# Order of the output projection, the logits and the slots in the groups of a fused decoder layer

**Profile.** The page is one execution under the profiler, slowest core; times in us unless marked ns, Lnnn a source line. Parts: engine busy times, 40 slices in busy tenths (PEclk is TensorE's granted clock), DMA queues, the critical chain, the costliest instruction groups (busy, mean ns, idle before and its releaser), DMA issues.

```text
span 739.0 us, 13490 instructions
## 1 busy us (share of the span) xinstructions
PE 603.9 (82%) x3148; PEld 310.8 (42%) x3149; DVE 491.2 (66%) x1381; ACT 327.7 (44%) x739; POOL 350.5 (47%) x433
## 2 busy tenths in 40 slices
PE   2897888879999899999999952199999999999910
PEld 0675334523244343535353432045555555555500
DVE  4677224771766859695878665177777777777796
ACT  3853644215566666666566331033333333333330
POOL 5865633331534677577758256223333333333353
PEclk9998986656999999999999995599999999999975
DMA  9802000067000101010101012633333333333397
GB/s 318 296 6 18 0 1 0 1 203 227 1 1 6 46 13 59 5 57 0 58 0 59 15 43 94 156 70 89 87 90 80 90 89 91 85 86 98 90 383 265
DMA packets 93219, 62.37 MB, mean 84 GB/s; under 512 B 68186, under 2 KB 78558, under 8 KB 93056
## 3 DMA queue, kind: packets, MB, share of 16 engines
q1 hardware_dynamic: 85168, 44.04, 22.0%
q0 software_dynamic: 6864, 16.86, 6.7%
q10 hardware_dynamic: 1152, 1.06, 0.6%
HBM read 27.97 MB, written 25.56 MB: 72 GB/s over the span
## 4 chain that ended last, share of the span: by engine, by line
PE 55%; DVE 14%; ACT 8%; issue 8%; DMA 6%; SPq 5%; POOL 2%; ACTq 1%; DVEq 0%; POOLq 0%
PE bank L1037 5%; PE bank L866 4%; PE bank L1163 4%; PE bank L1160 4%; PE bank L1161 4%; PE bank L891 3%; PE bank L855 3%; PE bank L1017 2%; PE bank L1172 2%; PE bank L1158 2%; PE bank L1019 2%; SPq L379 2%; PE bank L909 2%; DVE X L1639 2%; ACT STG L618 2%
## 5 line engine op out<-in xcount | busy, mean ns | idle before, releaser
L588 POOL DMA_INDIRECT y_rows<-AR x79 | 77.0, 974 | 163.5 <-ACT AR L815 160.1
L491 POOL TENSOR_TENSOR W<-STG,W 128x512 f16<-128x512 f32 (+1 forms) x48 | 56.2, 1171 | 104.9 <-ACT W L620 103.4
L804 ACT ACTIVATE AR<-AR 128x256 f32<-128x256 f32 x79 | 32.9, 417 | 157.0 <-DVE AR L1585 157.0
L548 POOL DMA_INDIRECT xs_rows<-AR,SLOT x64 | 63.4, 991 | 27.6 <-issue 18.0
L1410 DVE RECIPROCAL AR<-bank 128x512 f32<-128x512 f32 x16 | 53.7, 3354 | 34.1 <-PE bank L1037 34.1
L1585 DVE TENSOR_SCALAR AR<-bank 128x256 f32<-128x256 f32 x79 | 33.6, 425 | 49.2 <-PE bank L1163 47.8
L720 ACT ACTIVATE AR<-bank 128x512 f32<-128x512 f32 (+1 forms) x80 | 47.5, 594 | 39.3 <-PE bank L1023 39.2
L1160 PE MATMUL bank<-W,AR 128*128 x158 | 60.5, 383 | 0.0
L1161 PE MATMUL bank<-W,AR 128*128 x158 | 60.4, 382 | 0.0
L1396 DVE TENSOR_REDUCE MX<-bank 128x4 f32<-128x308 f32 x128 | 55.3, 474 | 3.4
L1601 DVE TENSOR_TENSOR AR<-bank,AR 128x256 f16<-128x256 f32 x79 | 33.5, 425 | 23.9 <-ACT AR L808 23.6
(11 more groups left out here) (229 smaller groups left out, 1420.8 us busy)
## 6 DMA issues: line engine op xcount, KB each, us to landing
W<-in_wexp SPq DMA_DIRECT2D x16, 768.0 KB, 5.0
W<-y_rows SPq DMA_DIRECT2D x8, 1024.0 KB, 14.2
X<-in_x SPq DMA_DIRECT2D x4, 1024.0 KB, 11.9
out<-X SPq DMA_DIRECT2D x8, 512.0 KB, 8.3
CST<-in_cst SPq DMA_DIRECT2D x1, 1309.0 KB, 8.4
AR<-xs_rows SPq DMA_TRANSPOSE x79, 2.7
AR<-xs_rows SPq DMA_DIRECT2D x79, 1.0 KB, 1.7
y_rows<-AR POOLq DMA_INDIRECT x79, 2.4
```

Source lines behind the costliest of these rows:

```text
L491: pool.tensor_tensor(w[:, 1], STG[:, q], w[:, 0], ALU.subtract).then_inc(s["w_split"], 1)
L548: pool.indirect_dma_start(xs_rows, bass.IndirectOffsetOnAxis(ap=SLOT[:, par, k, j:j + 1], axis=0), RB[:, par, j, :], None, bounds_check=XS ...
L588: pool.indirect_dma_start(y_rows, bass.IndirectOffsetOnAxis(ap=NIX[:, k:k + 1], axis=0), CY[:, k, :], None, bounds_check=TOPK * NTOK - 1, ...
```

**Timings so far.**

| | us |
|---|---|
| median of 3 runs | 739.7 (739.55 to 741.86) |
| the profiled execution | 740.91 |
| its span in the profile | 739.0 |
| PE busy | 603.9 (82%) |
| DVE busy | 491.2 (66%) |
| POOL busy | 350.5 (47%) |
| ACT busy | 327.7 (44%) |

**Task.**

```python
# cross attention, q = layernorm(x), k = v = ctx
attn = softmax(einsum('bhqd,bhkd->bhqk', qh * SCALE, kh))
out = einsum('bhqk,bhkd->bhqd', attn, vh) ...
x = x + out @ wo.T + bo
# router of the experts, xt = layernorm(x)
logits = xt @ Wg.T + bg
top_vals, top_idx = top_k(logits, 2)
rw = softmax(top_vals)
# ... the experts' outputs, weighted by rw, are added to x
```

**Modification.** In the TensorE body the output projection of group g - 1 goes ahead of the logits of group g - 2, and the product with the values of half 0 ahead of the prefix matmuls. In the VectorE body the addition and the statistics go ahead of the logits and top-2, and the slots go behind the reciprocal and product of half 0. The lists of ScalarE and GpSimd are as they were.

```diff
--- before.py
+++ after.py
@@ -1080,18 +1080,18 @@
                 if attn:
                     for c in range(NCH):
                         s2_scores(g, par, bp, 0, c)
+                if out:
+                    s2_out(g - 1)
                 if log:
                     if not nxt:
                         pe.wait_ge(s["run_s"], 5 * (g - 2))
                     s3_logits(g - 2)
-                if out:
-                    s2_out(g - 1)
                 if nxt:
                     s1_turn(g + 1)
+                if attn:
+                    s2_pv(g, b, 0)
                 if log:
                     s3_prefix(g - 2)
-                if attn:
-                    s2_pv(g, b, 0)
                 if nxt:
                     s1_q(g + 1)
                 if attn:
@@ -1489,15 +1489,15 @@
                 dve.tensor_copy(SLOT[:, par], SLF[:, :, :]).then_inc(s["slot_r"], 1)
 
             def body(g, b, par, b1=None, out=True, log=True, attn=True, nxt=True):
-                if log:
-                    s3_logits(g - 2, par, b - 1)
                 if out:
                     s2_x2(g - 1)
                     s3_stats(g - 1)
                 if log:
-                    s3_slots(g - 2, par)
+                    s3_logits(g - 2, par, b - 1)
                 if attn:
                     s2_attn(g, 0)
+                if log:
+                    s3_slots(g - 2, par)
                 if nxt:
                     s1_ql(g + 1, 1 - par)
                     s1_max(g + 1)
```

**Forecast.** No engine was taken as full: two chains ending almost together, VectorE's list and one through ScalarE, set the next group's maxima. Sum: 739.7 + 5 x 4.85 = 764 us, range 756 to 769.

**Effect.** New time over old: 1.0348, so slower.

The changed kernel takes 766.0 us (median of 8 runs, 763.1 to 769.9), the kernel before 740.2 us (8 runs, 739.5 to 741.9). The ratio is 1.0348, 95% interval 1.0323 to 1.0373: 25.8 us slower. The profiled execution of the changed kernel took 762.3 us, with a span of 760.6 us.

What follows compares the result with a forecast made beforehand.

Steps and rivals of the forecast that it cites:

- The delay and its size: In groups 2 to 6, difference, exponential, splits, root and query evacuation come 4.9 us later; counted as 5 x 4.85 us.
- No slack from the exponential to the query evacuation: ScalarE's chain from the small exponential through splits, root wait and normalisation to the query evacuation at 286.48 has no slack.
- VectorE's list grows by about 2 us and hides: VectorE's own list, with slots behind the first reciprocal and product, grows about 2 us, hidden under the later ScalarE chain.
- The last two of the groups with logits, counted at nothing: In the last two groups with logits, the old work is hidden behind the projections, so no time was added.
- The other side, that the delay would be absorbed (731 us): ScalarE's delay absorbed, additions carry their 1.7 us through: 5 x 1.7 = 8.5 us, 731 us; chance of faster 0.05.

**Why the prediction was right in its time, and where it missed.**

**Main cause.** In the changed kernel VectorE computes the logits, and with them the difference of the two largest, only after the addition and the statistics. ScalarE reads that difference in a small exponential at the head of its fixed list, and three weight conversions, the evacuation of the transposes, the third normalisation and the query evacuation stand behind it. It waited 33.8 us in five groups instead of 10.5, and the five groups became 196.8 us long instead of 173.9. Delaying only that subtraction in the old kernel, with no large piece moved, gave 770.6 us; the whole change gives 766.0 and the old kernel 740.2. Of the 25.8 us between them the five groups hold 23.0.

**The delay and its size: right.** Forecast was 4.85 us in each of five groups; measured are 4.6 (23.0 in all). The exponential's wait grew from 2.10 to 6.78 us in the group read.

**No slack from the exponential to the query evacuation: right.** The distance is 12.46 us after and 12.44 before. GpSimd's root follows the last weight split, and ScalarE waits for it 2.94 us after and 2.92 before. The Trainium skill, "Perfetto Trace Analysis", section "Tensor Engine Instruction (MATMUL, LD_WEIGHTS)", says that ScalarE, VectorE and GpSimd execute strictly in order. The trace agrees: the first weight piece began 0.46 us after the start of the late exponential (279.89 to 280.35), and 0.45 us after the early one in the kernel before (274.04 to 274.49).

**VectorE's list grows by about 2 us and hides: it hides, but the size was too large.** In the changed kernel the slots ended at 289.2, and VectorE's query part waited until 293.05 for ScalarE, 3.86 us:

```profile
289.02 0.17 DVE L1489 CAST SLOT<-SLF 128x8 int32<-128x8 f32 x1
...
293.05 1.41 DVE L1389 SCALAR_TENSOR_TENSOR AR<-bank,CST,AR 128x512 f16<-128x512 f32 x2 [3.86 <-ACT AR L706]
```

The kernel before:

```profile
287.39 1.40 DVE L1389 SCALAR_TENSOR_TENSOR AR<-bank,CST,AR 128x512 f16<-128x512 f32 x2
```

Reckoned from ScalarE's evacuation of the shifts at the head of the group (266.08 after, 264.91 before), the end of the slots is at 23.1 us, while the query part began at 22.5 us before (287.39 - 264.91). So the growth is 0.6 us. One reason is in the rows: the first operation of the slots took 1.11 us before and 0.28 us in its new place.

**The last two of the groups with logits, counted at nothing: this step failed.** They cost 1.8 us. The logits' matmuls no longer run in the wait ahead of the last output projection. TensorE stood idle 3.17 us and ran the projection at the lower rate. The kernel before, then the changed one, in the last body's timeline:

```profile
432.73 3.73 PE L1054 MATMUL bank<-CST,AR 128*128 128x256 f32 x16 [0.41 <-DVE AR L1412]
```

```profile
452.38 5.41 PE L1054 MATMUL bank<-CST,AR 128*128 128x256 f32 x16 [3.17 <-DVE AR L1412]
```

5 x 4.6 + 1.8 = 24.8 us, where 24.3 was forecast as 5 x 4.85 + 0. The two misses nearly cancel, and that the sum comes so close is in part luck.

**The other side, that the delay would be absorbed (731 us): ruled out.** ScalarE's later waits didn't shrink: its wait for the root is 14.4 us in five groups, 14.5 before.

**What the prediction did not see: the slots' new place is a second delay of its own.** It makes GpSimd's eight scatters start late, and the weight splits, the evacuation of the shifts and the next scores stand behind them. Moving the exponential out of the way in the changed kernel gave back only 7.8 us (758.3); putting the slots back alone gave nothing (768.4); both together gave 17.6 us (748.5). In the old kernel the slots behind the reciprocal, alone, cost 22 us or more. With the exponential late this second delay was covered, so it didn't change the forecast. Both edits leave 9 us of the 25.8. In the profiled execution 6.4 us more are in the five groups. VectorE waits there for TensorE's products in the maxima, 5.2 us in all and nothing before, and only in the four groups in which the granted clock falls below 1.00 there (to 0.51 in the longest of them); whether the clock is the cause was not tried. Another 2.1 us are in the last bodies, where the last projection again took 5.41 us instead of 3.73.

**TensorE's clock was not the path in the changed kernel's groups.** The query matmuls took 5.4 to 6.7 us instead of 3.70, in the group read at a granted clock of 0.50, which is 1.2 of 2.4 GHz. But with 28 added matmuls in each group, whose result nobody reads, the clock stayed at 1.00 in the group read, and the query matmuls took 3.68 us and the kernel still 766.9.

**What to carry to other kernels.**

When a piece is moved on one engine, follow each of its small results to the engine that reads it, and read how much stands behind the reader in that engine's fixed list: a 0.2 us operation at the head of a list delays everything there. Two delays in parallel lists don't add, and an experiment that removes only one can find the other in its place; remove both before the second is called harmless. A piece that fills a wait on TensorE can be worth more than its own time, as what follows the wait may run at half the clock.

**What the runs showed of the hardware.**

TensorE's clock fell behind some of its waits. The changed kernel's stretches, with the granted clock behind the five busy times:

```profile
282.50:286.00 3.50, 0.00 (x0) 0.00 (x0) 3.47 (x2) 2.86 (x5) 2.70 (x3) 0.91 0.00 0
286.00:292.00 6.00, 5.98 (x7) 2.52 (x8) 2.52 (x14) 2.96 (x7) 3.70 (x7) 0.50 0.05 17
```

PE was idle from 282.5 to 286.0, and the next 6 us ran at 0.50. It doesn't follow each time: in the changed kernel with the slots put back ahead of the reciprocal, the same matmuls took 3.70 us behind an idle time of 3.74 us in one group, and 6.31 us behind 3.73 us in another:

```profile
290.23 3.70 PE L981 MATMUL bank<-AR,CST 128*128 128x512 f32 x8 [3.74 <-ACT AR L699]
...
330.83 6.31 PE L981 MATMUL bank<-AR,CST 128*128 128x512 f32 x8 [3.73 <-ACT AR L699]
```

The length of the wait alone doesn't tell it either. In the old kernel with the slots behind the reciprocal, 1.58 us of waiting (272.38 to 273.95) stood between matmuls at 1.00 and matmuls at 0.52.

With the added matmuls in the gap of the changed kernel it stayed at 1.00:

```profile
282.00:286.00 4.00, 4.00 (x37) 2.93 (x30) 3.24 (x6) 3.04 (x6) 2.31 (x2) 1.00 0.00 0
286.00:290.00 4.00, 4.00 (x36) 3.85 (x36) 2.08 (x7) 1.08 (x3) 2.83 (x5) 1.00 0.02 4
```

The Trainium skill, "TensorE: Matmul & The Clock Gate", section "What's actually happening", says that half rate is the default state and that activity of the array lifts it. The rows here agree in that: 0.50 behind the idle stretch, 1.00 with the gap filled. Which of the shorter waits bring the lower rate is not shown.
